# The adjacency mask moves from VectorE to ScalarE, and the scores subtract it

### What does this kernel compute?

```python
Wh = einsum('bnd,od->bno', layernorm(x), W)
e  = (Wh @ a1)[:, :, None] + (Wh @ a2)[:, None, :]
e  = where(e > 0, e, 0.2 * e)
e  = where(adj == 0, -inf, e)            # adj: int32, 0 or 1
alpha = softmax(e, axis=-1)              # rows without neighbours give 0
x  = x + einsum('bij,bjo->bio', alpha, Wh)
# then: layernorm, router (top 2 of 8), expert MLPs with gelu, weighted sum, residual
```

### What does the change do?

The mask is made by one activation of ScalarE in place of one VectorE instruction. It reads the int32 adjacency as unsigned and computes Relu(1e36 - 1e36 * adj), so 1e36 where there is no edge and 0 where there is one. It stands behind the roots at the beginning of ScalarE's step. The scores subtract this number instead of adding -1e36. The bias of the activation is a constant that GpSimd fills at the start.

```diff
@@ -8,6 +8,7 @@
 F32R = mybir.dt.float32r
 BF16 = mybir.dt.bfloat16
 I32 = mybir.dt.int32
+U32 = mybir.dt.uint32
 ALU = mybir.AluOpType
 ACT = mybir.ActivationFunctionType
 AX_X = mybir.AxisListType.X
@@ -16,6 +17,7 @@
 EPS = 1e-5
 SLOPE = 0.2
 MASKED = -1e36
+FAR = 1e36
 FLOOR = -1e31
 TINY = 1e-30
 TOPK = 2
@@ -78,7 +80,7 @@
     LOW_EARLY = 5
     KE = TOPK * E
     LN_DOWN = 30
-    FIRST_CONSTS, CONSTS = 5, 11
+    FIRST_CONSTS, CONSTS = 6, 12
 
     BATCHES = ((0,), (1,), *((n, n + 1) for n in range(2, STEPS - 2, 2)), (STEPS - 2,), (STEPS - 1,))
     BT = TS * max(map(len, BATCHES))
@@ -186,7 +188,9 @@
 
         xall = sb("xall", [P, NT, XW])
         adj_sb = sb("adj_sb", [P, 2, TS, W], I32)
-        mneg = sb("mneg", [P, 2, TS, W])
+        far = sb("far", [P, 1])
+
+        mfar = sb("mfar", [P, 2, TS, W])
         st1 = sb("st1", [P, 2, TS, 6])
         mv1 = sb("mv1", [P, 2, TS, 2])
 
@@ -279,7 +283,7 @@
             "prow_T", "prow_copied", "pads_made", "pay_cleared", "sorted_made",
             "x_loaded0", "x_loaded1", "x_loaded2", "x_loaded3", "adj_loaded0", "adj_loaded1",
             "var1_made", "var2_made", "ln_made", "rough_made", "dve_root", "rstd_made",
-            "mneg_made", "xT_ready", "xT_copied", "ej_ready", "wh_ready", "wh_copied",
+            "mask_made", "xT_ready", "xT_copied", "ej_ready", "wh_ready", "wh_copied",
             "scores_made", "bias_made", "exps_made", "p_made", "rinv_made", "pT0_ready", "pT1_ready", "pT0_copied", "pT1_copied",
             "O_ready", "x1_made", "shift_made", "xn_made",
             "logits_read", "gap_made", "ew_made", "picks_made", "rank_ready", "rank_read", "base_made",
@@ -362,7 +366,7 @@
 
             def load_adj(p):
                 if p >= 2:
-                    sp.wait_ge(s["mneg_made"], p - 1)
+                    sp.wait_ge(s["mask_made"], p - 1)
                 sp.dma_start(adj_sb[:, p % 2], adj_t[:, TS * p:TS * (p + 1), :]).then_inc(s[f"adj_loaded{p % 2}"], 16)
 
             def load_raw(e):
@@ -514,6 +518,7 @@
             built(pool.tensor_scalar(center[:, :], ident[:, :], -1.0 / P, None, ALU.add))
             built(pool.memset(ln_shift[:, :], -0.5 * LN_DOWN * math.log(2.0)))
             built(pool.memset(var[:, :, :, :], 1.0))
+            built(pool.memset(far[:, :], FAR))
             assert done == FIRST_CONSTS
             built(pool.memset(ones_bf[:, :], 1.0))
             built(pool.affine_select(out=before[:, :], in_=ones_bf[:, :], compare_op=ALU.is_gt, fill=0.0,
@@ -620,6 +625,16 @@
                 act.activation(rough[:, n % 2], lnvar[:, n % 2], ACT.Exp, bias=ln_shift[:, :], scale=-0.5)\
                    .then_inc(s["rough_made"], 1)
 
+            def mask(B):
+                act.wait_ge(s[f"adj_loaded{B % 2}"], 16 * (B // 2 + 1))
+                if B == 0:
+                    act.wait_ge(s["consts"], FIRST_CONSTS)
+                if B >= 2:
+                    act.wait_ge(s["scores_made"], B - 1)
+
+                act.activation(mfar[:, B % 2], adj_sb[:, B % 2].bitcast(U32), ACT.Relu, bias=far[:, :], scale=-FAR)\
+                   .then_inc(s["mask_made"], 1)
+
             def copy_PT(D, g):
                 act.wait_ge(s[f"pT{g}_ready"], D + 1)
                 if D >= 1:
@@ -636,6 +651,8 @@
             def run(n, A, B, C, D_, E_, F):
                 if 1 <= n <= STEPS + 3:
                     roots(n, B, E_)
+                if B is not None:
+                    mask(B)
                 if ends_batch(F):
                     b = batch_of[F]
                     act.wait_ge(s["gap_made"], b + 1)
@@ -899,12 +916,6 @@
                 ch.close()
                 yield
 
-            def mask(B):
-                dve.wait_ge(s[f"adj_loaded{B % 2}"], 16 * (B // 2 + 1))
-                dve.tensor_scalar(mneg[:, B % 2], adj_sb[:, B % 2], 0, MASKED, ALU.is_equal, ALU.mult)\
-                   .then_inc(s["mneg_made"], 1)
-                yield
-
             def newton(n, B, E_):
 
                 ch = Chain(dve, s, "dve_root", n - 1, 2)
@@ -927,13 +938,13 @@
             def scores(C):
                 ch = Chain(dve, s, "dve_bias", C, 2)
                 u = C % 2
-                dve.wait_ge(s["mneg_made"], C + 1)
+                dve.wait_ge(s["mask_made"], C + 1)
                 dve.wait_ge(s["ej_ready"], C + 1)
                 if C >= 2:
                     dve.wait_ge(s["exps_made"], 2 * (C - 1))
                 for t in range(TS):
-                    last = dve.tensor_tensor_reduce(sc[:, u, t], mneg[:, u, t], ps_ej[:, bass.ts(t // 2, W)], 1.0,
-                                                    -3e38, ALU.add, ALU.max, smax[:, u, t:t + 1])
+                    last = dve.tensor_tensor_reduce(sc[:, u, t], ps_ej[:, bass.ts(t // 2, W)], mfar[:, u, t], 1.0,
+                                                    -3e38, ALU.subtract, ALU.max, smax[:, u, t:t + 1])
                     if t == TS - 1:
                         last.then_inc(s["scores_made"], 1)
                     yield
@@ -1129,7 +1140,7 @@
 
                     weave(last_rank)
                 some = lambda g, p: g(p) if p is not None else None
-                weave(one_by_one(some(scores, C), some(stats1, A), some(mask, B), some(residual, D_), some(soften, C)),
+                weave(one_by_one(some(scores, C), some(stats1, A), some(residual, D_), some(soften, C)),
                       one_by_one(newton(n, B, E_) if 1 <= n <= STEPS + 3 else None,
                                  last_rank, place(batch_of[F]) if ends_batch(F) else None,
                                  take_logits(n, E_) if E_ is not None else None,
```

### What did one profiled run look like?

One profiled execution on the slowest core, in us unless ns is written; L12 is line 12 of the kernel. 1 busy time (PEld: TensorE's weight loads), 2 busy tenths in 40 slices (PEclk: granted clock), 3 DMA queues, 4 the chain that ended last, 5 costly groups with the idle time before them and its releaser, 6 DMA issues.

```text
span 520.9 us, 11971 instructions
## 1 busy us (share of the span) xinstructions
PE 398.8 (77%) x3048; PEld 385.7 (74%) x3048; DVE 383.0 (74%) x1570; ACT 368.6 (71%) x933; POOL 324.9 (62%) x335
## 2 busy tenths in 40 slices
PE   2976687675676554003999999999999899999992
PEld 2866687674575543002999999999999899999991
DVE  1789989999999875600677777777777577777772
ACT  1587768679779752101988888888898687887880
POOL 2633573477777777776266666666636567566665
PEclk9998777779779755555999999999999899999998
DMA  7576576694535121589458587474334744593370
GB/s 231 152 232 204 203 281 207 205 221 156 168 129 159 65 95 62 176 271 327 130 147 270 150 270 243 145 222 131 103 92 114 222 140 118 157 321 112 108 234 24
DMA packets 66563, 91.08 MB, mean 175 GB/s; under 512 B 11345, under 2 KB 48887, under 8 KB 66496
## 3 DMA queue, kind: packets, MB, share of 16 engines
q1 hardware_dynamic: 55296, 67.85, 42.8%
q0 software_dynamic: 10112, 21.40, 12.1%
q10 hardware_dynamic: 1088, 1.08, 0.6%
HBM read 119.80 MB, written 36.44 MB: 300 GB/s over the span
## 4 chain that ended last, share of the span: by engine, by line
PE 46%; DVE 18%; POOL 13%; issue 9%; DMA 5%; SPq 4%; ACT 3%; POOLq 0%; DVEq 0%; ACTq 0%
PE bank L868 17%; PE pair L846 9%; PE hid_a L846 8%; POOL rows_by_second L555 6%; POOL rows_by_first L555 5%; PE duo L857 3%; DMA wexp<-split_weights 2%; DVE pay L982 2%; DVE ex L959 2%; PE duo L772 2%; SPq L440 2%; DVE st L990 2%; PE duo L835 1%; DVE sc L935 1%; POOL out_dram L590 1%
## 5 line engine op out<-in xcount | busy, mean ns | idle before, releaser
L868 PE MATMUL bank<-hid_split,wexp 128*128 128x256 f32 x936 | 130.6, 288 | 1.3 <-DVE hid_split L1191 0.6
L590 POOL DMA_INDIRECT part_by_second<-sc,xall x78 | 85.6, 1097 | 52.5 <-DVE sc L1210 40.6
L868 PEld LDWEIGHTS bank<-hid_split,wexp 128*128 128x128 f32 x936 | 116.4, 190 | 2.2 <-DMA wexp<-split_weights 1.2
L590 POOL DMA_INDIRECT out_dram<-sc,xall x78 | 83.2, 1067 | 50.0 <-DVE sc L1210 35.3
L1191 DVE TENSOR_TENSOR hid_split<-ex,hid_split 128x512 fp32r<-128x512 f32 x156 | 100.1, 683 | 4.3 <-ACT hid_split L715 4.3
L715 ACT CAST hid_split<-ex 128x512 fp32r<-128x512 f32 x156 | 90.2, 642 | 0.0
L555 POOL DMA_INDIRECT rows_by_first<-pay x64 | 64.6, 1009 | 36.8 <-issue 19.9
L1182 DVE TENSOR_SCALAR sc<-bank,wexp 128x256 f32<-128x256 f32 x78 | 37.7, 484 | 60.8 <-PE bank L868 60.8
L555 POOL DMA_INDIRECT rows_by_second<-pay x64 | 64.1, 1002 | 19.5 <-issue 19.2
L695 ACT ACTIVATE ex<-hid_a,wexp 128x256 f32<-128x256 f32 x156 | 61.3, 476 | 18.2 <-PE hid_a L846 18.1
L695 ACT ACTIVATE ex<-pair,wexp 128x256 f32<-128x256 f32 x156 | 61.2, 475 | 15.1 <-PE pair L846 14.4
(11 more groups left out here) (158 smaller groups left out, 710.7 us busy)
## 6 DMA issues: line engine op xcount, KB each, us to landing
wexp<-split_weights SPq DMA_DIRECT2D x78, 514.0 KB
wexp<-split_weights SPq DMA_DIRECT2D x78, 512.5 KB
xall<-rows_by_first SPq DMA_DIRECT2D x39, 264.0 KB, 3.2
adj_sb<-in_adj_dram SPq DMA_DIRECT2D x16, 512.0 KB, 3.9
split_weights<-wexp SPq DMA_DIRECT2D x8, 1024.0 KB, 6.1
xall<-rows_by_second SPq DMA_DIRECT2D x39, 132.0 KB, 2.1
xall<-part_by_second SPq DMA_DIRECT2D x39, 128.0 KB, 2.1
xall<-in_x_dram SPq DMA_DIRECT2D x16, 256.0 KB, 5.6
```

Of the source, the lines that this page charges most:

```text
L590: pool.indirect_dma_start(out=dram[:, :], out_offset=bass.IndirectOffsetOnAxis(ap=in_row(n, c, pos, 1).bitcast(I32), axis=0), in_=yw[:, n ...
L868: last = pe.matmul(ps_yT[:, 0:SLOTS], weight(weight_slot(n), 1, wpart, c).bitcast(F32R), hid_split[:, n % 2, hpart, c].bitcast(F32R), star ...
```

### How long did it take before?

| | |
|---|---|
| median of 3 runs | 522.53 us (520.49 to 524.0) |
| profiled execution, its own time | 522.62 us |
| its span | 520.9 us |
| mean granted TensorE clock | 0.877 |
| busy over the span: TensorE, VectorE, ScalarE, GpSimd | 398.8, 383.0, 368.6, 324.9 us |
| VectorE busy from 60 to 100 us, from 100 to 140 us | 37.33 us, 38.94 us |
| ScalarE busy in the same two stretches | 32.36 us, 29.75 us |
| GpSimd busy in the same two stretches | 20.68 us, 30.53 us |

### What happened to the run time?

The edit hardly moved the run time (-0.47%).

The changed kernel took 519.40 us in the median of 20 runs (516.37 to 522.68), the kernel before 521.66 us in 20 runs beside it (518.51 to 525.10). The ratio is 0.9953 with a 95% interval of 0.9934 to 0.9973: faster by 0.5%, some 2.5 us (0.0047 of 521.66). The forecast was 518.5 us. The profiled execution took 521.25 us and its span was 519.5 us, at a mean granted TensorE clock of 0.866.

What follows compares the result with a forecast made beforehand. The prediction took part 1, the first 230 us, to be bounded by VectorE with TensorE and by GpSimd's scatters, side by side. It summed 522.5 - 2.5 - 2 + 0.5 = 518.5 us, range 512.5 to 523.5 us.

Steps and rivals of the forecast that it cites:

- VectorE in the early steps: Early steps of part 1, where GpSimd still waits for VectorE: 0.3 us saved a step over eight steps, about 2.5 us.
- The sign that the forecast went by: GpSimd's waits for VectorE in part 1, 13.0 us in all, taken to mark early steps where shorter VectorE work helps.
- GpSimd, forecast 2 us: Part 1: if the mask slows the scatter beside it, 0.5 us back a step; half counted over eight steps, 2 us.
- the two limits lie side by side: Part 1: a two-graph step's eight scatters on GpSimd, some 10.1 us, take about as long as VectorE and TensorE need.
- ScalarE, forecast 0.5 us of cost: ScalarE's steps in part 1: the 1.1 us mask fits idle time ahead of two copies; 0.5 us lost in tighter steps.
- The way to a slower end, 531 us: Late ScalarE steps: mask delays copies and exponentials 1.1 us over eight steps, nothing won elsewhere; slower by over 1%: 0.13.

### Why the forecast had the direction right and was too large

The forecast was 4 us faster, the measurement 2.5 us (0.9953, 0.9934 to 0.9973). The main cause of the outcome: VectorE loses one instruction of about 0.7 us in each of 16 steps, and most of that time comes back as a wait ahead of the residual, the instruction that follows, mostly for TensorE. All 16 masks had taken 11.5 us in the trace before. The waits ahead of the residual grew from 11.26 to 20.02 us over all pieces, by 8.8 us, which leaves 2.7 us, near the 2.5 measured. The growth itself is clear of the differences between traces: three kernels with the whole mask on VectorE had 10.4 to 11.4 us of such waits from 40 to 230 us, four with none of it there 16.4 to 20.1 us. The remainder is not, for the traces of one kind differ by 1 us and more. Taking nearly the whole mask from both engines from the third piece on won no more, 0.9967 (0.9942 to 0.9991).

- **VectorE in the early steps, forecast 2.5 us: likely right in mechanism, and in size as far as the intervals tell.** The forecast counted 0.3 us a step over eight early steps and took the rest of the saving for a longer wait. With the masks of the first eight pieces alone on ScalarE the kernel took 0.9960 of the time before (0.9929 to 0.9991), so 0.5 to 3.7 us less; with those of the last eight alone 0.9997 (0.9966 to 1.0029). In the first case 5.5 us of masks left VectorE and the waits ahead of the residual grew by 3.6 us over all pieces, in the second 6.0 us left and the waits grew by 6.2. The intervals overlap, and the medians, 520.80 and 521.21 us, lie closer than the ratios, so the split is likely rather than proved, and which of the early steps keep the saving isn't shown. The sign that the forecast went by was read too widely: the 13.0 us for which GpSimd waits for VectorE are one single wait of 13.05 us, ahead of the scatter at 96.21 us, and not a wait in each early step. That one term of the sum comes near the whole measured gain is in part luck.
- **GpSimd, forecast 2 us: this is the step that failed.** The forecast took the scatter beside each mask to lose 0.5 us, and counted half of that over eight steps, since GpSimd sets the end of part 1. The scatters did get shorter: 987 ns in the mean instead of 1013, and the longest were beside the mask: six took 1.39 to 1.63 us before, each beginning 0.02 to 0.12 us behind a mask, and none took over 1.36 us after. That is six masks of sixteen, and three of the six scatters lay at 61 to 96 us, where GpSimd was not yet full. It isn't the mask alone that does it: in the kernel with nearly no mask two scatters took 1.45 us, each beginning 0.10 or 0.11 us behind another VectorE instruction, of 0.72 us. The GPSIMD Engine Reference of the Trainium skill (section 1, Specifications) says that GpSimd shares its SBUF interfaces with VectorE and meets contention from some VectorE instructions; the shorter scatters agree with it, though no run shows of which kind the mask is. But what GpSimd saved became idle time: before, it did not once wait for VectorE behind 96 us, and in the changed kernel it waited 5.8 us in three places, 3.36 us of them ahead of the first scatter of pieces 12 and 13. In the changed kernel that scatter began 3.95 us behind the residual of piece 15 (198.34 to 202.29 us). The same distance behind the residual of the kernel before (201.01 us) gives 204.96 us, and its scatter began at 205.22 us: a faster GpSimd could have won 0.26 us there, not 2. From that scatter on GpSimd does set the end of part 1, as the forecast said: its last 32 scatters took 39.3 us from the first start to the last in both traces; but what starts them is VectorE. In two other traces with the mask on VectorE, which took the time of the kernel before (with a sixth slot in the ring 1.0001, with TensorE's transposes of x moved 1.0007), the scatter began 5.05 and 3.95 us behind that residual, so there a faster GpSimd could have won 1.1 us and nothing. The forecast itself said that the two limits lie side by side, and then still counted 2 us on one of them.
- **ScalarE, forecast 0.5 us of cost: it was nothing that can be measured.** The mask took 1.136 us (1.1 forecast), and went mostly into time in which ScalarE waited for TensorE: 24.2 us ahead of its two copies before (13.8 + 10.4), 11.3 us after (5.7 + 5.6). With nearly no mask from the third piece on, these waits rose to 22.5 us and the time was no better, 0.9967. ScalarE: Activation LUTs, of the Trainium skill (section What ACT_TABLE_LOAD costs), gives 280 ns and 0.833 ns for each column for an activation with a bias of one number a partition, so 1,133 ns as an estimate for 1,024 columns; the trace agrees with 1,136 ns, here with an unsigned integer input.
- **The way to a slower end, 531 us:** it would have needed steps in which ScalarE is late and holds up the others. It didn't come about.

A first reading of the trace was also wrong. The residual of the eighth piece waited 3.01 us for a slot of the ring of rows that GpSimd scatters from, and the lead over the kernel before fell there from 5.3 to 2.8 us, which looked like the place where the gain was lost. With a sixth slot that wait was gone, and the time was the same within the interval, 0.9958 (0.9923 to 0.9992). The waits ahead of the residual were 20.1 us either way, though with the sixth slot a low granted clock in one step (0.54) had its part in them. What exactly paces the later steps stays open: with TensorE's transposes of x taken out of the loop VectorE waited 12.9 us for TensorE in place of 17.0, in the fastest of its executions, and the kernel took about the time of the kernel before, 1.0002 (0.9970 to 1.0034).

### What carries over to other kernels?

When work leaves an engine, look at what ends the wait directly behind the removed instruction, step by step: where that wait is for another engine, the saving becomes idle time, and a sum of removed microseconds says little. Where two limits lie side by side, a gain on one of them is worth only the distance to the other, which two start times in each trace give (here 0 to 1.1 us in three traces). A sum of waits may be a single wait, so look at the timeline before you spread it over the steps. Before a wait in the trace is called the loss, take it away: another may stand right behind it.

### What was not expected of the hardware?

In the last steps of part 1 TensorE's granted clock weighs more than the mask does. The sixteen matmuls of P Wh took 3.97 us at 183.09 us, at half of the full clock (1.2 of 2.4 GHz, granted 0.50), against 2.02 us at 162.41 us at the full clock (granted 1.00): 1.95 us more, where the mask took 0.69 us. From 160 to 205 us, where the early stages run out of pieces, TensorE was busy 25.5 of 45 us at a mean granted clock of 0.63; from 60 to 110 us it was 36.6 of 50 us at 0.80. The change did not move the clock of the whole execution: its mean was 0.875 over the 20 runs of the changed kernel, and 0.876 and 0.875 over the 35 and 29 runs of the kernel before that stood beside the experiments. The timeline and the windows of the changed kernel (a window: busy time and instructions of each engine, granted clock, DMA share, GB/s):

```profile
162.41 2.02 PE L812 MATMUL pair<-Wh,PT 128*128 128x136 f32 x16
...
183.09 3.97 PE L812 MATMUL pair<-Wh,PT 128*128 128x136 f32 x16 [0.72 <-issue]
```

```profile
162.00:165.00 3.00, 2.87 (x26) 2.63 (x23) 3.00 (x26) 2.77 (x10) 2.39 (x3) 1.00 0.39 138
183.00:188.00 5.00, 3.97 (x16) 3.67 (x16) 1.88 (x15) 4.12 (x11) 3.78 (x5) 0.50 0.30 106
```
